# Coded stage of a transformer kernel: four partial sums shared between two engines instead of three

### Which function is being tuned?

```python
def dequant(q, s, g=128):          # q: [out, in] codes, s: [out, in//128] scales
    return (q.reshape(O, In // g, g) * s[:, :, None]).reshape(O, In)
gate_score = silu(einsum('bsh,ih->bsi', x, Wg))            # x: 2048 x 512, Wg, Wu: 1792 x 512
intermediate = gate_score * einsum('bsh,ih->bsi', x, Wu)
out = einsum('bsi,hi->bsh', intermediate, Wd)
```

### Which lines change?

In each half of a unit the scalar engine scales the first partial sum alone; VectorE adds the second, third and fourth to it in the same tile, each waiting for the one before. GpSimd's additions are gone, and the waits for them now look at VectorE's semaphore. TensorE's wait for a bank is renumbered to match.

```diff
--- before.py
+++ after.py
@@ -806,11 +806,6 @@
             nc.gpsimd.tensor_tensor(self.shift[:, r, tiles], self.negm[:, r, tiles], self.rstd[:, r, tiles], ALU.mult
                                     ).then_inc(self.s_shift, 1)
 
-        def total(m):
-            pool.wait_ge(self.s_tv, 2 * m + 2)
-            t = self.T[:, m % 4]
-            nc.gpsimd.tensor_tensor(t[:, 0, :], t[:, 0, :], t[:, 1, :], ALU.add).then_inc(self.s_sum, 1)
-
         def low(n):
             pool.wait_ge(self.s_hh, n + 1)
             nc.gpsimd.tensor_tensor(self.HL[:, n % 3, :], self.T[:, (2 * n + 1) % 4, 0, :],
@@ -838,15 +833,11 @@
         for L in range(3):
             power(L)
         for n in range(N0):
-            if n >= 1:
-                total(2 * n - 1)
             for L in (3, 4, 5):
                 if STATS_AT[L, 1] == n - 1:
                     power(L)
             if n >= 2:
                 low(n - 2)
-            total(2 * n)
-        total(2 * N0 - 1)
         low(N0 - 2)
         low(N0 - 1)
         power(6)
@@ -890,16 +881,16 @@
 
         def leave(n, g):
             m = 2 * n + g
-            for p, k in enumerate(bank_order(m)[0:2]):
-                act.wait_ge(self.s_gu, 4 * m + p + 1)
-                if n >= 2:
-                    if g == 0:
-                        act.wait_ge(self.s_h, n - 1)
-                    else:
-                        act.wait_ge(self.s_hlp, n - 1)
-                c = UNITS0[n][2] * 8 + g * 4 + k
-                nc.scalar.activation(self.T[:, m % 4, p, :], PB[k][:, :], ACT.Identity, scale=self.sgu[:, c:c + 1]
-                                     ).then_inc(self.s_ta, 1)
+            k = bank_order(m)[0]
+            act.wait_ge(self.s_gu, 4 * m + 1)
+            if n >= 2:
+                if g == 0:
+                    act.wait_ge(self.s_h, n - 1)
+                else:
+                    act.wait_ge(self.s_hlp, n - 1)
+            c = UNITS0[n][2] * 8 + g * 4 + k
+            nc.scalar.activation(self.T[:, m % 4, 0, :], PB[k][:, :], ACT.Identity, scale=self.sgu[:, c:c + 1]
+                                 ).then_inc(self.s_ta, 1)
 
         def split(q, src, ready, count):
             act.wait_ge(ready, count)
@@ -988,7 +979,7 @@
                     act.wait_ge(self.s_cd, 1)
                 fuse(FUSE_AT[n])
             leave(n, 1)
-            act.wait_ge(self.s_sum, 2 * n + 1)
+            act.wait_ge(self.s_tv, 6 * n + 3)
             nc.scalar.activation(self.T[:, 2 * n % 4, 0, :], self.T[:, 2 * n % 4, 0, :], ACT.Silu
                                  ).then_inc(self.s_silu, 1)
             if n in NORM_AT:
@@ -1080,17 +1071,20 @@
 
         def leave(n, g):
             m = 2 * n + g
-            for p, k in enumerate(bank_order(m)[2:4]):
-                dve.wait_ge(self.s_gu, 4 * m + p + 3)
-                dve.wait_ge(self.s_ta, 2 * m + p + 1)
+            for p, k in enumerate(bank_order(m)[1:4]):
+                dve.wait_ge(self.s_gu, 4 * m + p + 2)
+                if p == 0:
+                    dve.wait_ge(self.s_ta, m + 1)
+                else:
+                    dve.wait_ge(self.s_tv, 3 * m + p)
                 c = UNITS0[n][2] * 8 + g * 4 + k
-                t = self.T[:, m % 4, p, :]
+                t = self.T[:, m % 4, 0, :]
                 nc.vector.scalar_tensor_tensor(t, PB[k][:, :], self.sgu[:, c:c + 1], t, ALU.mult, ALU.add
                                                ).then_inc(self.s_tv, 1)
 
         def times_up(n):
             dve.wait_ge(self.s_silu, n + 1)
-            dve.wait_ge(self.s_sum, 2 * n + 2)
+            dve.wait_ge(self.s_tv, 6 * n + 6)
             t = self.T[:, (2 * n + 1) % 4, 0, :]
             nc.vector.tensor_tensor(t, t, self.T[:, 2 * n % 4, 0, :], ALU.mult).then_inc(self.s_h, 1)
 
@@ -1318,10 +1312,10 @@
         def left(m, k):
 
             p = bank_order(m).index(k)
-            if p < 2:
-                pe.wait_ge(self.s_ta, 2 * m + p + 1)
+            if p == 0:
+                pe.wait_ge(self.s_ta, m + 1)
             else:
-                pe.wait_ge(self.s_tv, 2 * m + p - 1)
+                pe.wait_ge(self.s_tv, 3 * m + p)
 
         def down(q, js=range(4)):
             v, b, first, last = VISIT[q]
```

### What did one profiled run look like?

The page is one execution under the profiler, slowest core; times in us unless marked ns, Lnnn a source line. Parts: engine busy times, 40 slices in busy tenths (PEclk is TensorE's granted clock), DMA queues, the critical chain, the costliest instruction groups (busy, mean ns, idle before and its releaser), DMA issues.

```text
span 1412.6 us, 22295 instructions
## 1 busy us (share of the span) xinstructions
PE 1335.7 (95%) x8176; PEld 1106.7 (78%) x8176; DVE 904.2 (64%) x1641; ACT 745.4 (53%) x1512; POOL 359.5 (25%) x262
## 2 busy tenths in 40 slices
PE   4999999999999977999899899999999999999996
PEld 3788888888888755788688687787888888888885
DVE  6888888887888885766766687766622222223445
ACT  4777686777767785655655666633221121123332
POOL 4010100001110104666666576621110030120000
PEclk9999999999999999999999999999999999999998
DMA  3300000000000012200210220010000020000001
GB/s 142 103 1 1 1 0 0 0 0 0 0 0 0 20 51 67 75 1 2 81 38 1 74 76 8 16 46 23 23 23 23 0 67 0 23 1 0 31 30 60
DMA packets 15495, 39.24 MB, mean 28 GB/s; under 512 B 2240, under 2 KB 2624, under 8 KB 14912
## 3 DMA queue, kind: packets, MB, share of 16 engines
q1 hardware_dynamic: 15424, 38.30, 8.2%
HBM read 34.10 MB, written 4.19 MB: 27 GB/s over the span
## 4 chain that ended last, share of the span: by engine, by line
PE 81%; DVE 11%; ACT 3%; issue 2%; DMA 2%; POOL 1%; SPq 0%; DVEq 0%; ACTq 0%; POOLq 0%
PE PB L63 17%; PE PB L65 17%; PE PB L64 17%; PE PB L1441 6%; PE PB L1443 6%; PE PB L550 5%; PE PB L513 2%; PE PB L565 2%; PE PB L538 2%; DVE tT L1088 1%; PE PB L1314 1%; DVE taKTT L423 1%; DVE anmx L431 1%; DMA tRGI<-in_gu 1%; DVE X L1105 1%
## 5 line engine op out<-in xcount | busy, mean ns | idle before, releaser
L1088 DVE SCALAR_TENSOR_TENSOR tT<-PB,tsgu,tT 128x512 f32<-128x512 f32 x224 | 157.8, 746 | 115.3 <-PE PB L1443 90.9
L812 POOL TENSOR_TENSOR tT<-tT 128x512 f32<-128x512 f32 x112 | 170.0, 1517 | 160.3 <-DVE tT L1088 160.3
L901 ACT ACTIVATE tT<-PB,tsgu 128x512 f32<-128x512 f32 x224 | 142.0, 686 | 114.6 <-PE PB L1443 107.5
L1441 PE MATMUL PB<-tXTH,tQ 128*128 128x512 f32 x448 | 179.2, 400 | 21.2 <-ACT tT L901 10.5
L341 ACT ACTIVATE taPR<-PB,anmx 128x128 f32<-128x128 f32 (+1 forms) x512 | 174.0, 429 | 35.8 <-DVE anmx L431 33.3
L1443 PE MATMUL PB<-tXTL,tQ 128*128 128x512 f32 x448 | 176.4, 394 | 0.0
L280 POOL TENSOR_TENSOR taRA<-taRA,taRB 128x512 f32<-128x512 f32 x32 | 44.9, 1404 | 391.0 <-DVE taRB L406 391.0
L1278 DVE TENSOR_TENSOR tHF<-PB,tSG 128x512 f32<-128x512 f32 x40 | 27.7, 692 | 180.8 <-PE PB L65 180.8
L431 DVE TENSOR_REDUCE anmx<-PB 128x2 f32<-128x512 f32 (+1 forms) x192 | 128.4, 684 | 16.3 <-PE PB L533 9.0
L63 PE MATMUL PB<-tXTH,tGUH 128*128 128x512 f32 x320 | 125.2, 391 | 0.0
L1441 PEld LDWEIGHTS PB<-tXTH,tQ 128*128 128x128 f32 x448 | 85.0, 190 | 51.0 <-DVE tT L1088 17.8
(11 more groups left out here) (171 smaller groups left out, 3190.3 us busy)
## 6 DMA issues: line engine op xcount, KB each, us to landing
tRGI<-in_gu SPq DMA_DIRECT2D x14, 512.0 KB, 4.9
tRG<-in_gu SPq DMA_DIRECT2D x10, 512.0 KB, 3.5
X<-in_x SPq DMA_DIRECT2D x8, 512.0 KB, 3.5
out<-X SPq DMA_DIRECT2D x8, 512.0 KB, 2.8
tRDI<-in_d SPq DMA_DIRECT2D x14, 256.0 KB, 2.7
tSC<-in_sd SPq DMA_DIRECT2D x14, 256.0 KB, 4.2
X<-in_wqkvo SPq DMA_DIRECT2D x3, 1024.0 KB, 7.4
tRD<-in_d SPq DMA_DIRECT2D x10, 256.0 KB, 3.2
```

The lines of the kernel that those rows point to most:

```text
L812: nc.gpsimd.tensor_tensor(t[:, 0, :], t[:, 0, :], t[:, 1, :], ALU.add).then_inc(self.s_sum, 1)
L901: nc.scalar.activation(self.T[:, m % 4, p, :], PB[k][:, :], ACT.Identity, scale=self.sgu[:, c:c + 1]).then_inc(self.s_ta, 1)
L1088: nc.vector.scalar_tensor_tensor(t, PB[k][:, :], self.sgu[:, c:c + 1], t, ALU.mult, ALU.add).then_inc(self.s_tv, 1)
L1441: nc.tensor.matmul(PB[k][:, :], self.Q[i % 6][:, g, k, :], self.XTH[:, b, k, :], start=True, stop=False)
```

### What were the times without the change?

| | |
|---|---|
| median of 3 runs | 1415.07 us (1414.2 to 1416.7) |
| profiled execution: time, span | 1414.42 us, 1412.6 us |
| granted TensorE clock, mean | 0.99 |
| TensorE busy | 1335.7 us (95%) |
| VectorE busy | 904.2 us (64%) |
| scalar engine busy | 745.4 us (53%) |
| GpSimd busy | 359.5 us (25%) |

### Faster or slower?

Slower: a run takes 2.4% more time than it did.

| | before | after |
|---|---|---|
| median | 1415.01 us | 1448.74 us |
| lowest to highest (4 runs each) | 1414.2 to 1416.7 | 1446.8 to 1449.8 |
| profiled execution, span | 1412.6 us | 1447.0 us |
| ratio after / before | | 1.0235, 95% interval 1.0218 to 1.0253 |

The account below looks back on a forecast made before the run. The prediction took TensorE to set the pace, with VectorE's third add as what counts. Visit ends 9, weight tiles 8 and norms and fuse tiles 3 made 20 us on 1415, so 1435 us, range 1421 to 1456.

Parts of the forecast that it names:

- TensorE sets the pace and a plain unit hides the added work: Between 540 and 920 us: TensorE takes 6.3 us a unit; VectorE needs 4.5 + 0.7 us in a plain one.
- A chain costs more than two overlapping adds: VectorE, each half unit: three chained adds take at least 2.24 us against 1.41 for two, 0.83 us more.
- Ends of visits: Four residual adds (0.68 us each) end each of some eleven visits: about 0.8 us of stall each, 9 in all.
- Weight tiles: Fourteen tiles at 1.5 + 0.8 us of VectorE each, over by 1.2: 17 us, half taken as hidden in existing stalls.
- Norms and fuse tiles near the end add about 3: Near the end, norms and fuse tiles were to add about 3 us.
- The other side: Work soaks into VectorE's idle time, lighter scalar engine shortens TensorE's waits (14 us): 1409 us; faster by over 0.2%, chance 0.06.

### Why was the prediction right about the direction and short on the size?

Forecast were 1435 us (1421 to 1456) and slower with a chance of 0.87. Measured were 1448.7 us, 33.7 us more, where 20 were forecast.

**The main cause of the loss.** VectorE now adds three partial sums into one tile, one after the other, and each frees a PSUM bank only when its turn comes: 2.46 us a half unit instead of 1.41. TensorE waits where it needs such a bank at once. With the banks released as before and the same number of operations on VectorE (two scaled adds into two tiles, then their sum), the kernel took 1426.7 us: 22.0 of the 33.7 us were gone. The largest single place is the gate half after TensorE has turned a normalised tile in bank 0, where the bank filled last is the first that the next half wants. With the old sharing (scalar engine two banks, VectorE two, GpSimd the sum) in just these 12 halves the kernel took 1433.9 us, 14.8 back; with it in the 12 halves after those, 1442.6, 6.1 back. Some of both gains is clock; without it about 10 and 4 us are left. The rest of the loss is VectorE's other work bunched beside units that leave it only 0.71 us of idle time in one piece. The first of these comparisons is not pure: the two adds and their sum take 2.13 us per half where the chain takes 2.46, and VectorE frees two banks there and not three. Which of the two, the waiting of one add for the other or the third bank, weighs more is not shown.

**TensorE sets the pace and a plain unit hides the added work.** Right: a unit without anything extra took 6.35 us before and after.

**A chain costs more than two overlapping adds, at least 0.83 us per half.** Right in kind, low in size: it is 1.05 us (2.46 against 1.41), because 0.10 us pass between one chained add and the next. VectorE has 1.24 us of idle time in a plain unit, where 1.1 were forecast, but only 0.71 of them in one gap that other work can use.

**Ends of visits (four residual adds in a row), 0.8 us each, 9 in all.** Somewhat low: the six with nothing else beside them cost 1.14 us each, 6.9 us; the other five lie in units that also have turned tiles or weight tiles.

**Weight tiles (units that are the first to use a new tile of weights), 8 us.** Too high: these units lost 5.3 us, two ends of visits among them; at 1.14 us an end some 3.0 are left. The forecast used 1.5 us for one scaling of the down weights, its time beside a busy GpSimd. With GpSimd quiet it is 0.68, and with that its own sum, 14 x (0.68 + 0.8 - 1.1), halved as it was, gives 2.7 us. The forecast had counted relief of GpSimd as worth little; with GpSimd kept busy by a sum a half that nobody reads, the whole kernel took 6.5 us more.

**"Norms and fuse tiles near the end add about 3."** This is the step that failed. The two stretches with turned tiles (units 5 to 9 and 45 to the end) lost 5.6 + 13.0 = 18.6 us, with three ends of visits and 1.6 us of lower clock in them; at 1.14 us an end some 13.6 are left where 3 were forecast. The forecast counted VectorE's work and gave this term no working; it did not look at the order of the banks: in 12 halves the bank that is filled last is the one wanted first in the next half. There the chain is paid as delay, 3.96 against 3.20 us in a plain case of it, while VectorE still has a gap just before; the twelve together went from 42.3 to 55.5 us.

**The clock.** Not in the forecast. Two stretches at the lower granted level ahead of the stage, which the trace before does not have, make 3.0 us, and one in unit 8 makes 1.6: together 4.6 of the 34.4 us between the two traces. The two ahead of the stage lie over code that the change leaves alone. Two such stretches were also in the trace of the changed kernel with its residual adds split into two pairs, and none in the two traces in which the 12 turned gate halves had the old sharing. What made the clock fall there is not shown, so these 3.0 us are not shown to be an effect of the change. Without them the loss is some 31 us, still well over the 20 forecast.

**The other side**, the lighter scalar engine making TensorE's waits on it shorter by up to 14 us: TensorE's coded matmuls waited 10.3 us for the scalar engine after and 10.5 before, since in most of these waits the scalar engine itself had waited for a DMA (22.1 us in all after, 17.7 before). Only the 3.7 us that their weight loads had waited for it are gone.

### What carries over to other kernels?

When work moves to an engine that frees buffers for the bottleneck, count two things apart: its busy time per unit against the pace, and for each buffer the time from its filling to its release against the time until it is wanted again. A sum that is chained through one tile puts its whole length on the last buffer; look for the places where the order of buffers turns round. If an engine must take a third operation, one that stands behind the release (a sum of two tiles) can cost far less than one that is the release: here 11.7 us against 33.7.

### What did the runs show of the hardware?

- Two scaled adds of 128x512 (f32, PSUM and SBUF in, SBUF out) into two tiles take 1.41 us together, and three chained by a semaphore take 2.46, though each alone lasts 0.75. The pair overlaps by 0.08 us (2 x 0.746 against 1.41); the chain has gaps of 0.10 us between its adds (2.46 against 3 x 0.75, over two gaps).
- VectorE's product of two SBUF tiles lasts 1545 ns in the mean beside GpSimd's sums, 684 beside a quiet GpSimd, and 1165 with GpSimd made busy again. The scaled add, which has one of its two tiles in PSUM, stays at 746 to 750 in all three. The Trainium skill says in "SBUF — State Buffer", section "Who interferes with whom", that a VectorE instruction with two SBUF inputs contends with a GpSimd instruction that reads SBUF, and one with at most one SBUF input, outside the 2-port performance modes, does not. These runs agree on both.
- The granted clock fell to its lower level (0.50) in short stretches, mostly in or behind waits of TensorE, but not behind each such wait: ahead of the stage TensorE waited 0.78 and 1.40 us in both traces, and only the one after shows a fall behind them (the window from 534 to 537 us, 0.50 against 1.00).
